# A decoder layer on one core: other places for VectorE's side work in batches 1 to 3, and values weighed in three products of rounded parts in two groups of the last batch

### What is the reference?

```python
q = q * cos + _rotate_half(q) * sin
k = k * cos + _rotate_half(k) * sin
scores = jnp.einsum('bhqd,bhkd->bhqk', q, k) / math.sqrt(HD)
scores = jnp.where(causal[None, None], scores, jnp.finfo(jnp.float32).min)
probs = jax.nn.softmax(scores.astype(jnp.float32), axis=-1).astype(q.dtype)
out = jnp.einsum('bhqk,bhkd->bhqd', probs, v)
...
h = hidden_states + a
m = _moe(_layernorm(h, ln2_w, ln2_b), w_gate, we1, be1, we2, be2)
return h + m
...
# beside it, for the next batch: threshold at the 153rd largest of each row
topk_vals = jax.lax.top_k(sim, k)[0]
threshold = topk_vals[:, :, -1:]
```

### What does the change do?

In batches 1 and 2 the search rounds stand in other slots, with the same number in each group. In the first group of batches 1 to 3 the moments of the finished batch are taken between the rotations of heads 0 and 1, and its output is written straight after, rather than after head 1's slot. GpSimd's last two products for the mixer are called in a later slot. In groups 1 and 2 of the last batch ScalarE copies values and transposed probabilities out of PSUM twice (rounded and full), GpSimd subtracts to get the low parts, and TensorE weighs the values as high by high, low by high and high by low; there the weighing stands after the next head's query projection. The new buffers lie over `ws`, `xn`, `Vg` and `PrPT`.

```diff
-    return ((1, (1, 0, 0, 0), (0, 0, 0, 2), 0), (2, (1, 1, 0, 0), (0, 0, 0, 5), 0), (2, (1, 1, 0, 0), (0, 0, 0, 5), 0),
-            (2, (1, 1, 1, 1), (0, 0, 0, 4), 0))[g]
+    return ((0, (1, 1, 0, 1), (0, 0, 0, 1), 0), (3, (1, 1, 0, 1), (0, 0, 0, 3), 0), (3, (1, 1, 0, 1), (0, 0, 0, 3), 0),
+            (3, (1, 1, 0, 1), (0, 0, 0, 4), 0))[g]
+def in_parts(b, g):
+    return b == B - 1 and g in (1, 2)
...
+            def total_products(q):
                 pool.drain()
                 tt(ee[:, E2S, :], ee[:, E2S, :], ee[:, E2, :], ALU.add).then_inc(s_pq, 1)
                 tt(ev, ev, kvr[:, 1, :], ALU.add).then_inc(s_pq, 1)
...
+            def values_lo(b, g, t):
+                if in_parts(b, g):
+                    pool.wait_ge(s_Ve, 4 * (b * NG + g) + t + 1)
+                    tt(Vl[:, t, :], Vf[:, t, :], Vh[:, t, :].bitcast(F32), ALU.subtract).then_inc(s_Vs, 1)
+
+            def probs_lo(b, g, hh):
+                if in_parts(b, g):
+                    for i, cols in enumerate((slice(0, 4 * P), slice(4 * P, 8 * P), slice(8 * P, 10 * P))):
+                        pool.wait_ge(s_PT, 3 * (4 * (b * NG + g) + hh) + i + 1)
+                        tt(PTl[:, cols], PTf[:, cols], PTh[:, cols].bitcast(F32), ALU.subtract).then_inc(s_PTs, 1)
...
                 if g == 0:
                     sines(4 * G, 0)
                     sines(4 * G, 1)
+                    root(("out", b - 1))
                     sines(4 * G + 1, 0)
                     sines(4 * G + 1, 1)
-                    root(("out", b - 1))
...
                 for hh in range(GH):
                     m, n = 4 * g + hh, 4 * G + hh
-                    if hh > 0:
+                    if hh == 0:
+                        values_lo(b, g, 3)
+                    else:
+                        probs_lo(b, g, hh - 1)
                         if m + 1 < HEADS:
                             sines(n + 1, 1)
-                        head_lo(n - 1, hh - 1)
+                        if more and hh == 2:
+                            total_products(4 * b + 4 + g)
+                        if not in_parts(b, g):
+                            head_lo(n - 1, hh - 1)
                     if m + 2 < HEADS:
                         sines(n + 2, 0)
+                    if hh > 0 and in_parts(b, g):
+                        head_lo(n - 1, hh - 1)
                     if more and hh == 1:
                         sum_products(4 * b + 4 + g)
+                probs_lo(b, g, 3)
...
+            def pt_out_in_parts(n):
+                for i, (part, cols) in enumerate(((SA, slice(0, 4 * P)), (SB, slice(4 * P, 8 * P)), (SC, slice(8 * P, 10 * P)))):
+                    act.wait_ge(s_T, 3 * n + i + 1)
+                    bank = ps[:, part, 0:cols.stop - cols.start]
+                    nc.scalar.copy(PTh[:, cols], bank)
+                    nc.scalar.copy(PTf[:, cols], bank).then_inc(s_PT, 1)
...
                 if g == 0:
                     for hh in range(2):
                         rotate(G, g, hh, 0)
                         rotate(G, g, hh, 1)
-                    moments(h)
+                        if hh == 0:
+                            moments(h)
+                    normed_to(("out", b - 1), h, fo).then_inc(s_fin, 1)
                 search(k, START)
...
-                    if g == 0 and hh == 1:
-                        normed_to(("out", b - 1), h, fo).then_inc(s_fin, 1)
...
+            def weigh_values_in_parts(b, g, hh):
+                G = b * NG + g
+                n, done = 4 * G + hh, heads_in_parts(b, g)
+                cols = slice(hh * P, (hh + 1) * P)
+                at = {j: slice(P * o, P * (o + TC - j)) for j, o in enumerate((0, 4, 8, 7))}
+                pe.wait_ge(s_OT, n + 1)
+                for i, j in enumerate((0, 1, 3, 2)):
+                    pe.wait_ge(s_PT, 3 * n + (1, 2, 2, 3)[i])
+                    if hh == 0:
+                        pe.wait_ge(s_Vs, done + j + 1)
+                    for w in (Vh, Vl):
+                        mm(ps[:, PV, j * P:T], w[:, j, cols], PTh[:, at[j]], start=(i == 0 and w is Vh), stop=False,
+                           skip_group_check=True)
+                for i, j in enumerate((0, 1, 3, 2)):
+                    pe.wait_ge(s_PTs, 3 * (done + hh) + (1, 2, 2, 3)[i])
+                    ins = mm(ps[:, PV, j * P:T], Vh[:, j, cols], PTl[:, at[j]], start=False, stop=(i == 3),
+                             skip_group_check=True)
+                ins.then_inc(s_PV, 1)
...
                     if m + 2 < HEADS:
                         project_head(b, g2, h2, 0)
+                        if hh > 0 and in_parts(b, g):
+                            weigh_values_in_parts(b, g, hh - 1)
                         project_head(b, g2, h2, 1, range(C - 2))
```

More of the change, by code:

```diff
@@ L81, in rounds, with heads_in_parts @@
         return 1, (1, 1, 1, 0), (1, 1, 1, 2), 1
-    return ((1, (1, 0, 0, 0), (0, 0, 0, 2), 0), (2, (1, 1, 0, 0), (0, 0, 0, 5), 0), (2, (1, 1, 0, 0), (0, 0, 0, 5), 0),
-            (2, (1, 1, 1, 1), (0, 0, 0, 4), 0))[g]
+    return ((0, (1, 1, 0, 1), (0, 0, 0, 1), 0), (3, (1, 1, 0, 1), (0, 0, 0, 3), 0), (3, (1, 1, 0, 1), (0, 0, 0, 3), 0),
+            (3, (1, 1, 0, 1), (0, 0, 0, 4), 0))[g]
+def in_parts(b, g):
+    return b == B - 1 and g in (1, 2)
+def heads_in_parts(b, g):
+    return GH * sum(in_parts(i, j) for i in range(B) for j in range(NG) if (i, j) < (b, g))
 def product_bank(j):
@@ L192, in decoder @@
         r1 = sb("r1", [P, 6, TC])
+        with ExitStack() as part:
+            ws_lo = sb("ws_lo", [P, 2, HALF], F32R, part)
         ws = sb("ws", [P, 2, HALF])
@@ L195, in decoder @@
         x2 = sb("x2", [P, TC, D])
+        with ExitStack() as part:
+            xn_lo = sb("xn_lo", [P, C * (T + 1)], F32R, part)
         xn_ = sb("xn", [P, C * (T + 1)])
@@ L200, in decoder @@
         qk = sb("qk", [P, 2, 2, T])
+        with ExitStack() as part:
+            Vg_hi = sb("Vg_hi", [P, C * (T + 1)], F32R, part)
         Vg_ = sb("Vg", [P, C * (T + 1)])
+        with ExitStack() as part:
+            PrPT_hi = sb("PrPT_hi", [P, 20 * P], F32R, part)
         PrPT = sb("PrPT", [P, 20 * P])
@@ L226, in decoder @@
         PT13 = PrPT[:, P * 14:P * 18]
+        PTh = PrPT_hi[:, P * 10:P * 20]
+        PTf, PTl = xn_[:, 0:P * 10], xn_lo[:, 0:P * 10]
+        Vh = Vg_hi[:, 0:TC * D].rearrange("p (t d) -> p t d", t=TC)
+        Vf, Vl = [x[:, :, :].rearrange("p a (c n) -> p (a c) n", c=2) for x in (ws, ws_lo)]
         cmp_ = rc[:, 1, 0:3 * TC * E * E].rearrange("p (a t e j) -> p a t e j", a=3, t=TC, e=E)
@@ L320, in decoder @@
         s_Ve = sem("Ve")
+        s_Vs = sem("V_split")
+        s_PTs = sem("PT_split")
         s_sh = sem("sh")
@@ L602, in _ @@
                     sum_products(EXPS_AT.index(j - 1))
+                    total_products(EXPS_AT.index(j - 1))
                 if j in AHEAD_AT:
@@ L615, in slots_of_group @@
                     sines(4 * G, 1)
+                    root(("out", b - 1))
                     sines(4 * G + 1, 0)
                     sines(4 * G + 1, 1)
-                    root(("out", b - 1))
+                values_lo(b, g, 0)
+                values_lo(b, g, 1)
                 if more:
                     ev_products(4 * b + 4 + g)
+                values_lo(b, g, 2)
                 for hh in range(GH):
                     m, n = 4 * g + hh, 4 * G + hh
-                    if hh > 0:
+                    if hh == 0:
+                        values_lo(b, g, 3)
+                    else:
+                        probs_lo(b, g, hh - 1)
                         if m + 1 < HEADS:
                             sines(n + 1, 1)
-                        head_lo(n - 1, hh - 1)
+                        if more and hh == 2:
+                            total_products(4 * b + 4 + g)
+                        if not in_parts(b, g):
+                            head_lo(n - 1, hh - 1)
                     if m + 2 < HEADS:
                         sines(n + 2, 0)
+                    if hh > 0 and in_parts(b, g):
+                        head_lo(n - 1, hh - 1)
                     if more and hh == 1:
                         sum_products(4 * b + 4 + g)
+                probs_lo(b, g, 3)
                 if g < NG - 1:
@@ L858, in values_out @@
                     act.wait_ge(s_V, 4 * G + 4 + t + 1)
-                    nc.scalar.copy(Vg[:, t, :], ps[:, PJ + t, :]).then_inc(s_Ve, 1)
+                    if in_parts(b, g):
+                        nc.scalar.copy(Vh[:, t, :], ps[:, PJ + t, :])
+                        nc.scalar.copy(Vf[:, t, :], ps[:, PJ + t, :]).then_inc(s_Ve, 1)
+                    else:
+                        nc.scalar.copy(Vg[:, t, :], ps[:, PJ + t, :]).then_inc(s_Ve, 1)
                 if g == 0:
@@ L878, in slots_of_group @@
                         values_out(3)
-                    else:
+                    elif not in_parts(b, g):
                         ot_out(n - 1, g, hh - 1)
@@ L884, in slots_of_group @@
                         swapped(G2, g2, h2, 0)
```

(14 more changed lines are left out.)

### Where does the old version spend its time?

One profiled execution on the slowest core, in us unless ns is written; L12 is line 12 of the kernel. 1 busy time (PEld: TensorE's weight loads), 2 busy tenths in 40 slices (PEclk: granted clock), 3 DMA queues, 4 the chain that ended last, 5 costly groups with the idle time before them and its releaser, 6 DMA issues.

```text
span 1897.4 us, 22229 instructions
## 1 busy us (share of the span) xinstructions
PE 1774.1 (93%) x7392; PEld 1289.8 (68%) x7392; DVE 1333.3 (70%) x2654; ACT 976.4 (51%) x1958; POOL 677.0 (36%) x468
## 2 busy tenths in 40 slices
PE   8987988898989999999999999999999999999798
PEld 3433465676756677777767877777767877777576
DVE  7998887878777659788786588878876264453522
ACT  5656365656654455566544465556552353453322
POOL 3667434535463524234222223324312221221122
PEclk9998999999999899999999999999999999999899
DMA  7767544254374673524254543551434544142341
GB/s 298 280 214 280 205 155 172 76 191 159 102 284 154 239 250 111 172 89 128 106 222 156 210 140 83 178 163 57 170 143 168 194 139 155 60 140 91 131 150 50
DMA packets 110706, 306.71 MB, mean 162 GB/s; under 512 B 5488, under 2 KB 79600, under 8 KB 95232
## 3 DMA queue, kind: packets, MB, share of 16 engines
q1 hardware_dynamic: 108000, 286.36, 42.8%
q10 hardware_dynamic: 2592, 18.93, 2.7%
HBM read 230.82 MB, written 74.45 MB: 161 GB/s over the span
## 4 chain that ended last, share of the span: by engine, by line
PE 52%; DVE 20%; ACT 9%; DVEq 9%; POOL 5%; issue 3%; DMA 1%; ACTq 1%; POOLq 0%; SPq 0%
PE ps L1562 11%; PE ps L1564 10%; PE ps L1563 10%; PE ps L1636 5%; PE ps L1675 5%; DVEq L111 3%; PE ps L1543 3%; DVE m L108 2%; DVE qk L1070 2%; PE ps L1554 2%; POOL sh L571 2%; ACT signs L776 2%; DVE wkv L1184 2%; DVE PrPT L1094 2%; DVEq L1065 1%
## 5 line engine op out<-in xcount | busy, mean ns | idle before, releaser
L571 POOL TENSOR_TENSOR sh<-sh,rope 128x512 f32<-128x512 f32 x128 | 176.5, 1379 | 442.5 <-ACT sh L815 328.9
L1562 PE MATMUL ps<-xh,w 128*128 128x512 f32 x768 | 312.0, 406 | 5.3 <-ACT rc L978 2.7
L1564 PE MATMUL ps<-xh,w 128*128 128x512 f32 x768 | 300.8, 392 | 0.0
L1563 PE MATMUL ps<-xl,w 128*128 128x512 f32 x768 | 300.2, 391 | 0.0
L824 ACT ACTIVATE PrPT<-ps,nmax 128x128 f32<-128x128 f32 (+3 forms) x256 | 132.2, 526 | 123.7 <-DVE nmax L1086 122.9
L776 ACT ACTIVATE signs<-tk,cand,sgn 128x512 bf16<-128x512 f32 x186 | 150.2, 810 | 80.8 <-DVE cand L1125 62.8
L1562 PE MATMUL ps<-w,oh 128*128 128x512 f32 x448 | 182.9, 408 | 5.4 <-POOL ol L592 3.7
L1636 PE MATMUL ps<-qk 128*128 128x128 f32 (+3 forms) x512 | 171.2, 455 | 7.8 <-DVE qk L1070 7.8
L1564 PE MATMUL ps<-w,ol 128*128 128x512 f32 x448 | 175.3, 391 | 0.0
L1563 PE MATMUL ps<-w,oh 128*128 128x512 f32 x448 | 175.1, 391 | 0.0
L1675 PE MATMUL ps<-PrPT,Vg 128*128 128x256 f32 (+3 forms) x512 | 160.0, 458 | 13.3 <-ACT PrPT L835 13.3
(11 more groups left out here) (200 smaller groups left out, 3674.4 us busy)
## 6 DMA issues: line engine op xcount, KB each, us to landing
w<-w_scratch SPq DMA_DIRECT2D x60, 2048.0 KB, 8.0
w_scratch<-w SPq DMA_DIRECT2D x18, 2048.0 KB, 10.4
w<-w_scratch SPq DMA_DIRECT2D x72, 512.0 KB, 7.0
ws<-in_wset SPq DMA_DIRECT2D x36, 512.0 KB, 5.8
kvr_scratch<-h SPq DMA_DIRECT2D x48, 256.0 KB, 5.9
w_scratch<-w ACTq DMA_DIRECT2D x6, 2048.0 KB, 12.6
wkv<-kvr_scratch SPq DMA_DIRECT2D x16, 768.0 KB, 4.9
qk<-in_wset ACTq DMA_DIRECT2D x10, 512.0 KB, 6.3
```

What stands on the lines that cost most here:

```text
L571: tt(sh[:, a, :], sh[:, a, :], rope[:, 1, :], ALU.mult).then_inc(s_rs, 1)
L1562: mm(dst, ah, bh, start=start, stop=False, skip_group_check=True)
L1563: mm(dst, ah, bl, start=False, stop=False, skip_group_check=True)
L1564: ins = mm(dst, al, bh, start=False, stop=stop, skip_group_check=True)
```

### How long did it take before?

| what | value |
|---|---|
| median of 3 runs | 1901.49 us (1896.28 to 1901.66) |
| profiled execution, its own time | 1899.29 us |
| its span in the profile | 1897.4 us |
| PE (TensorE matmul) busy | 1774.1 us, 93% |
| DVE (VectorE) busy | 1333.3 us, 70% |
| ACT (ScalarE) busy | 976.4 us, 51% |
| POOL (GpSimd) busy | 677.0 us, 36% |
| mean granted TensorE clock | 0.976 of full speed |

### Faster or slower?

The edit hardly moved the run time (+0.37%).

The changed kernel takes 1904.32 us (median of 19 runs, 1900.5 to 1912.35) against 1897.71 us for the kernel before (19 runs, 1892.35 to 1903.32). The ratio is 1.0037, with a 95% interval of 1.0025 to 1.005: slower by 7 us. The forecast was 1891 us.

A forecast was written before the change was run, and what follows sets the result against it. The prediction took TensorE, busy 93% of the span, to bound the kernel. Its terms summed as 1901.5 - 7 (rounds) - 3 + 1 (output moved forward) - 1.6 (weighing) = 1891 us, range 1882 to 1901.

The forecast's parts named there:

- the price of moving moments, root and output forward: Batches 1 and 2: the output write, moved before head 0's maxima with 3 us of estimated slack, gives 1 us back.
- The gain of that step: Batches 1 and 2: moving the output write forward saves 3 us of TensorE's 7.9 us of waits for normalised probabilities.
- The search rounds: Batches 1 and 2: rounds taken from the groups' tails save 7 us of TensorE's 10.4 us of waits for additions to h.
- the moved rounds land where normalised probabilities wait for TensorE, not the reverse: Batches 1 and 2: in their new slots the moved search rounds were taken to delay nothing; no cost was counted.
- The three products of parts: Batch 3: weighing takes 1.8 us in place of 2.0, saving 0.2 us in each of eight heads, 1.6 us.
- The way to the other side: Strongest case for slower: some 17 us lost against 5 won, giving 1908 us; chance of slower by over 0.3%: 0.08.
- a delay of head 0's maxima: Case for slower: moments and output before head 0's maxima delay them beyond the slack, 3 us in each of three batches.
- longer tails of the groups: Case for slower: the halvings' counts keep the tails of the groups as long as before; no size of its own.
- waits for GpSimd's low parts: Case for slower, batch 3: the three weighing products wait for the low parts GpSimd subtracts, 1 us a head.

### Why was the prediction wrong?

The forecast was 1891 us, 10 us faster; measured was 1904.32 us, 1.0037 times the kernel before, some 7 us slower. The main cause is the order in which head 1's query is rotated in the first group of batches 1 and 2. Its rotation was put behind the finished batch's moments on VectorE and, on GpSimd, its sine behind the root of those moments. TensorE, which needs the query's PSUM bank for the third tile of values, then waits 4.33 us and, in the trace, works for about 7 us at 1.2 GHz. With the root alone put back behind the sines the wait was 1.66 us and the time 0.9963 of the kernel before, where the whole change gave 1.0037: about 14 us. The move of moments, root and output alone, on the kernel before, gave 1.0044. With all three put back in the changed kernel it was 0.9959, hardly better than with the root alone.

- The step that failed is the price of moving moments, root and output forward: "moved forward it falls before head 0's maxima, where I estimate 3 us of slack", with a price of 1 us. Where the changed kernel put them, the root's place alone cost about 14 us. I looked for the cost at the probabilities of head 0, for which TensorE doesn't wait at all in the changed kernel. The diff showed the moments between two rotations and the root ahead of two sines, and I didn't follow who waits for the second rotation. The kernel's code says it (values wait for the rotations), and the trace of before showed how tight it was: TensorE already waited 1.0 us for a rotated tile there.
- The gain of that step was right in kind: two waits of 3.6 us for head 2's probabilities, 7.3 us in all, went away, and 3 us was forecast for them. The rows read for the prediction began at 780 us, behind batch 1's first group, and so showed only one of the two.
- The search rounds were to save 7 us of the 10.4 us of waits for the addition to h, and these waits did fall, by 9.1 of 11.8 us in the whole of batches 1 and 2. The sentence "the moved rounds land where normalised probabilities wait for TensorE, not the reverse" missed: waits of 1.85 us appeared before head 3's transposes, in the slot that got a round. The larger part of them is GpSimd's last two products, called a slot later, for which the prediction had no term. With rounds and parts as in the change but these products early and the moments at their old place, those waits were 0.72 us in the middle groups and the kernel took 0.9926 of the time before, 14 us less (4 runs). With the products late it was 0.9959. So the rounds were worth more than forecast, and the late products cost about 6 us, by ratios whose intervals just overlap (0.9908 to 0.9944 and 0.9943 to 0.9975).
- The clock was not in the sum. The same work in the two batches kept TensorE busy for 783.6 us in the changed kernel, 777.6 in the one before, 777.3 with the root alone put back and 772.1 in the fastest, the one with moments, root, output and products at their old places. Of that they ran 33, 23, 17 and 10 us at half clock. In these traces it is about half of the change's loss, of the root's gain and of the fastest kernel's gain. The changed kernel's trace was its slowest run, so the clock's share of its median loss can be smaller.
- The three products of parts: 0.2 us a head were forecast, and a group of four heads became 0.9 us shorter. The weighing itself gave only half of that, 0.1 us a head. In whole runs the gain didn't show: alone the parts measured 1.0015, with an interval from 1.0001 to 1.0028. In that kernel's trace 6.6 us more at half clock, in the last batch's experts, took it back; whether the parts bring them about is open.
- The way to the other side that the prediction named gave 1908 us by a delay of head 0's maxima, longer tails of the groups and waits for GpSimd's low parts. None of these happened: TensorE didn't wait for head 0's probabilities, the waits at the tails fell, and the groups in parts got shorter. Its sum was off too: 17 us lost against 5 won makes 1913.5 us, not 1908.

### What carries over to other kernels?

When work is moved ahead of something, follow every engine that feeds that something, in the order of its own queue: a short instruction that waits for the moved work blocks all that stands behind it in that queue. Expect a new wait on TensorE to cost more than its length: here 4.33 us of waiting was followed by about 7 us at half clock, which is 3.4 us more. Read its cost from busy time over the same work, not from idle time alone. Where a change has several parts, time them apart: here the moved rounds gained some 14 us, and the moved moments and late products together lost more than that.

### What did the runs show of the hardware?

- Whether a wait brings the clock down is not settled by its length alone. In the kernel before, the 3.63 us wait in batch 1 was followed by stretches at full clock (749 to 756 us, first row), the 3.66 us wait in batch 2 by half clock (1155 to 1160 us, second row):

```profile
749.00:756.00 7.00, 6.28 (x31) 1.00 0.89 214
...
1155.00:1160.00 5.00, 4.75 (x16) 0.50 1.13 269
```

- Nor does it take a wait of 3 us. In the changed kernel two waits of 1.86 us before head 3's transposes end at 767.05 and 908.62 us; the first left the clock at full speed, the second was followed by some 3 us at half clock:

```profile
767.00:775.00 8.00, 7.95 (x39) 1.00 0.00 0
...
907.00:915.00 8.00, 6.38 (x26) 0.79 0.13 34
```

- VectorE's instructions grow beside GpSimd's. Four normalising passes over 128x512 from SBUF to SBUF took 1.91 us with GpSimd idle, 2.85 us beside one of its products and 4.76 us beside three. The rotation of head 1's query took 1.73 us beside a sine and 0.69 us otherwise. The Trainium skill ("SBUF — State Buffer", "Who interferes with whom") says that an instruction of VectorE with two inputs in SBUF, or in its faster two-port modes, contends with GpSimd where they share ports, and that the one issued first holds them for its whole instruction. The rotation, an addition of two tiles in SBUF, agrees: it began at 713.57 us, 0.08 us behind a sine that ran until 714.76. Whether the normalising passes run in such a mode is not shown here; what the rows show is that they grow with the products beside them.
- A root over 128x4 values took 1.01 us on GpSimd, nearly as long as its product over 128x512 (1.28 us).
